# Moving the first image's normalisation to VectorE, sharing its query and key copies between two queues, and splitting expert weights later

## The chip, the cores and the metric

The kernel runs as one program on all 8 cores of one Trainium2 chip. Each core computes 4 of the 32 images by itself. The metric is the device time of the slowest core in microseconds (us). On a core, TensorE (PE), VectorE (DVE), ScalarE (ACT), GpSimd (POOL) and SyncE (SP) run their own instruction lists in order, and meet through semaphores. SP and ACT also issue the DMAs (rows SPq and ACTq).

## The reference, cut to what matters

The network has six parts on images of 32 x 32 pixels and 64 channels. Only the first one, attention in shifted 8 x 8 windows with four heads, and the preparation of weights beside it are touched:

```python
h = _ln(x, ln1_g, ln1_b)                       # layer norm over 64 channels
win = _window_partition(roll(h, (-4, -4)), 8)  # 16 windows of 64 pixels
q, k, v = split(win @ qkv_w + qkv_b, 3)
attn = q @ k.T * hd ** -0.5 + bias + mask
out = softmax(attn) @ v
x = x + window_reverse(out @ proj_w + proj_b)
x = x + gelu(_ln(x, ln2_g, ln2_b) @ fc1_w + fc1_b) @ fc2_w + fc2_b
# then: a gated pair layer, attention over all 1024 pixels,
# a layer of 32 experts (weight1, weight2), attention, a layer of 8 experts
```

## The kernel before

Every float32 matrix product is made of float16 products of high and low halves: x is cut into a high half (rounded) and a low half (the rest), and so are the weights. `ORDER` is a list, written out by hand, of steps per engine: `blocks: norm 0 3` calls step 3 of `norm` for image 0 on that engine, `setup: take 0` a step of the setup stage, `pool: load 2` a step of the stage of 32 experts. An engine executes its list strictly in order, so a wait of one step holds all steps behind it on that engine.

For image n of the first part the steps are:

- `norm n 0` sum and centred values (DVE), square (ACT); `norm n 1` sum of squares (DVE), reciprocal root (POOL, L104); `norm n 2` the product with it (`norm_apply`, L111), the high half (ACT, L117) and the low half (`cut_low`, L125). Before, L111 and L125 run on POOL for all images. POOL also adds the bias row of the projection (`add_row`, L699).
- `norm n 3` eight transposes into windows (PE, L160) and their copy to `xT` (DVE, L150); `norm n 4` the products for queries and keys (PE, L397 and L398, into two PSUM banks), their high half (ACT, L620) and their low half (DVE, L526).
- `lay_image` copies both halves by DMA within the on-chip memory into the layouts `qg` (queries) and `km` (keys) that the scores read: 2 + 4 transfers from the high half, 1 + 2 from the low half. Before, all nine go through SP (L473, L478). The semaphore `laid` counts them.
- `norm n 7` the products for the values (PE, L770, L771) after the low half is taken, and their copies `vf` (ACT, L628, semaphore `v_taken`).
- Four chunks c of `score n c` (PE, L790, L797) and the negative maximum (DVE, L531), `shift n c` (PE, L803) and the exponential (ACT, L637), `turn n c` (PE, L816) and its copy `pt` (ACT, L643), `weigh n c` (PE, L835); `windows n 0`, `windows n 1` the division (DVE, L537, L539) and the high half of the result (ACT); `merge n` the projection and the residual (DVE, L550).

`score n 0` waits for `v_taken` to reach min(n + 2, 4) when n > 0: the scores of image 1 use banks 0 and 1, which the values of image 2 pass through, so they wait for `norm 2 7` on ACT.

The experts' weights come in 12 pieces through a ring of two staging buffers: `load c` (ACT's queue, L1430) may start when VectorE has made the low half of piece c - 2; `weights c` waits on ACT for the landing and makes the high half (L1435); `weights c` on DVE makes the low half (L1291):

```python
def load(c):
    elif c >= STAGED:
        act.wait_ge(weights_cut, c - STAGED + 1)
    act.dma_start(net.staged[0:rows, c % STAGED], ...)
def weights(c):
    act.wait_ge(net.piece_loaded[c % STAGED], 16 * (c // STAGED + 1))
    nc.scalar.activation(high, piece, ACT.Copy).then_inc(weights_high, 1)
```

The setup stage feeds the small weights through PE (`feed j`, L357) into the banks of `FED_BANKS`, and ACT and DVE split them there (`take j`, L268, L269, L320, L321); `bias` splits the relative position bias (L329, L330), `join` waits for the late part of the weights (L310), `pairs` prepares rows for later parts (L336 to L344).

Of the kernel before, what the change touches and what calls it, by code (L numbers as in the profile page):

```python
# [210 lines left out]
def stage_setup(net, d, k):  # L211
# [11 lines left out]
    FED_BANKS = (0, 1, 2, 6, 7, 6)  # L223
# [177 lines left out]
def stage_blocks(net):  # L401
# [67 lines left out]

    def sync(sp):  # L470
        def lay(n, p, src, q_parts, k_parts):
            for part in q_parts:
                sp.dma_start(qg[2 * HD * part:2 * HD * part + 2 * HD, p], src[0:C, :]).then_inc(laid, 16)  # L473
            for a in range(2):
                pair = C + 2 * HD * a
                for part in k_parts:
                    to = 2 * HD * part + HD * a
                    sp.dma_start(km[to:to + HD, p, :, a, :], src[pair:pair + 2 * HD, :]).then_inc(laid, 16)  # L478
# [24 lines left out]
        return {"mask": mask, "start": start}  # L503

    def vector(dve):
# [103 lines left out]
    def scalar(act):  # L609
# [75 lines left out]
        return {"norm": norm, "shift": shift, "turn": turn_p, "windows": windows, "wide": wide, "gate": gate,  # L685
                "last": last}

    def gpsimd(pool):
# [12 lines left out]
        def norm(n, step):  # L701
# [5 lines left out]
            if step == 2:  # L707
                norm_apply(nc, ln1, n + 1, wn, nc.gpsimd)
                cut_low(nc, ln1, n + 1, wn, wn["xn"], nc.gpsimd, C - 1)
                if first(n):  # L710
                    pool.wait_ge(net.rows_loaded, 16)
# [1178 lines left out]
def stage_route(net, d):  # L1890
# [268 lines left out]
    def tensor(pe):  # L2159
# [266 lines left out]
        pool: load 2, weights 1  # L2426
        blocks: shift 0 0, norm 2 2, shift 0 1, turn 0 0
        pool: weights 2
        blocks: shift 0 2, turn 0 1, norm 1 7
# [109 lines left out]
        blocks: start, norm 0 1, norm 0 2, norm 1 1, norm 1 2, norm 2 1, norm 2 2, windows 0 1, norm 3 1, norm 3 2  # L2539
# [271 lines left out]
```

## Time and profile before

| what | us |
|---|---|
| median of 3 runs (lowest, highest) | 391.6 (390.79, 392.4) |
| the profiled execution | 390.59 |
| its span on the slowest core, core 5 | 388.8 |
| the spans of the other cores | 384.9 to 387.5 |
| busy in the span of core 5: PE, DVE, ACT, POOL | 300.1, 299.0, 280.4, 240.8 |

The span runs from the first to the last instruction of a core. The profile of a core lists each instruction with its start and duration, and for an engine that was idle, what released it. The largest shares of the chain that ended last are PE 44%, DVE 21%, ACT 12% and POOL 10%, spread over many lines of at most 3% each. PEclk is the granted clock of TensorE: 1.0 is 2.4 GHz, 0.5 is 1.2 GHz; it stands at 1.00 too before the first change is recorded.

### The profile page before, as it was taken

To read this page: it belongs to the slowest core of one execution; us is meant where nothing else is said; L and a number is where in the kernel's file an instruction comes from. 1 tells how busy PE (TensorE), PEld (TensorE's weight loads), DVE (VectorE), ACT (ScalarE), POOL (GpSimd) and SP (SyncE) were. 2 spreads that over 40 slices of the span, in tenths; PEclk is the share of its full clock that TensorE was granted. 3 is DMA by queue.
4 is the path that set the end of the run, shared out by engine and by line. 5 is a ranking of instruction groups with operands and counts; after the bars stand their busy time and mean duration, and the time that the engine had idled before them with its cause. 6 is when DMAs were issued, how large, how long until landed. Compare 5 with 4: busy or idle time off the path is not lost.

```text
span 388.8 us, 10354 instructions; the slowest of 8 cores (384.9 to 388.8 us)
## 1 busy us (share of the span) xinstructions
PE 300.1 (77%) x4296; PEld 217.5 (56%) x4296; DVE 299.0 (77%) x567; ACT 280.4 (72%) x463; POOL 240.8 (62%) x193
## 2 busy tenths in 40 slices
PE   2359888687774568898999984669999999986661
PEld 1136555354543434685876872248987888982310
DVE  6667994879768266868369897899898898779896
ACT  2345876979585387968598943538898888968983
POOL 7652362161966959657386314225479999997974
PEclk9986996999997699999899995989999999999997
DMA  5655323101100120102010100001000000000001
GB/s 141 141 116 110 106 60 74 45 19 56 58 2 2 24 59 2 29 2 81 2 29 2 30 17 0 23 7 42 3 3 15 3 16 3 2 4 0 30 27 54
DMA packets 7977, 13.97 MB, mean 36 GB/s; under 512 B 1940, under 2 KB 3289, under 8 KB 7930
## 3 DMA queue, kind: packets, MB, share of 16 engines
q1 hardware_dynamic: 5900, 8.54, 9.3%
q10 hardware_dynamic: 2030, 4.76, 4.5%
q8 instruction: 34, 0.56, 0.6%
q14 instruction: 13, 0.11, 0.1%
HBM read 6.74 MB, written 1.05 MB: 20 GB/s over the span
## 4 chain that ended last, share of the span: by engine, by line
PE 44%; DVE 21%; ACT 12%; POOL 10%; issue 7%; DMA 4%; ACTq 1%; SPq 0%; DVEq 0%
PE banks L1155 3%; PE banks L1859 3%; PE banks L1861 3%; POOL work_rstd L104 3%; PE banks L139 2%; PE banks L1832 2%; ACT f_mixed_s L2116 2%; POOL work_hl L125 2%; PE banks L835 2%; DMA su_bias_f<-in_rpb_dram 2%; PE banks L816 2%; DVE work_xT L150 2%; PE banks L1874 1%; POOL a_prl L1761 1%; PE banks L1878 1%
## 5 line engine op out<-in xcount | busy, mean ns | idle before, releaser
L1761 POOL TENSOR_TENSOR a_prl<-a_pr,a_prh 128x896 f16<-128x896 f32 x32 | 60.6, 1912 | 25.8 <-ACT a_prh L1742 25.5
L104 POOL TENSOR_TENSOR work_rstd<-work_ss,nhalf 128x8 f32<-128x8 f32 x28 | 49.2, 1757 | 41.5 <-DVE work_ss L98 41.5
L1688 DVE TENSOR_REDUCE a_nmax<-banks 128x1 f16<-128x1024 f32 x32 | 39.1, 1221 | 2.2 <-PE banks L1832 1.2
L1085 ACT ACTIVATE a_ex<-banks,shift 128x1024 f32<-128x1024 f32 x32 | 34.7, 1108 | 6.2 <-PE banks L1142 5.9
L1737 ACT ACTIVATE a_pr<-banks 128x1024 f32<-128x1024 f32 x32 | 32.3, 1022 | 7.0 <-PE banks L1861 6.2
L125 POOL TENSOR_TENSOR work_hl<-work_xn,work_hl 128x504 f16<-128x504 f32 (+1 forms) x18 | 21.2, 1176 | 22.9 <-ACT work_hl L117 22.9
L1859 PE MATMUL banks<-a_qx,a_kh 128*128 128x128 f16 x256 | 32.2, 222 | 0.4 <-DVE a_qm L1692 0.4
L1861 PE MATMUL banks<-a_qm,a_kl 128*128 128x128 f16 x256 | 32.2, 222 | 0.0
L92 ACT ACTIVATE work_sq<-held 128x512 f32<-128x512 f32 x28 | 17.6, 629 | 18.6 <-DVE held L85 9.7
L1050 DVE TENSOR_TENSOR a_exl<-a_ex,a_exh 128x1024 f16<-128x1024 f32 x20 | 26.5, 1347 | 5.0 <-ACT a_exh L1092 5.0
L1742 ACT ACTIVATE a_prh<-a_pr 128x896 f16<-128x896 f32 x32 | 29.8, 950 | 0.4
L139 PE MATMUL banks<-half_consts,work_hl 128*128 128x128 f16 x224 | 19.5, 239 | 11.8 <-POOL work_hl L125 7.6
L1141 PE MATMUL banks<-work_xT 128*128 128x512 f16 x64 | 24.5, 383 | 4.2 <-DMA a_xTb<-work_xT 1.7
L1859 PEld LDWEIGHTS banks<-a_qx,a_kh 128*128 128x128 f16 x256 | 25.3, 99 | 3.9 <-DVE a_qm L1692 2.8
L1861 PEld LDWEIGHTS banks<-a_qm,a_kl 128*128 128x128 f16 x256 | 25.5, 99 | 0.9 <-issue 0.2
L139 PEld LDWEIGHTS banks<-half_consts,work_hl 128*128 128x128 f16 x224 | 15.5, 108 | 16.9 <-issue 9.5
L1142 PE MATMUL banks<-work_xT,a_xTb 128*128 128x512 f16 x64 | 24.5, 383 | 0.0
L150 DVE COPY work_xT<-banks 128x1024 f16<-128x1024 f16 x24 | 16.4, 685 | 10.4 <-PE banks L139 10.3
L1879 PE MATMUL banks<-a_vl,a_prh 128*128 128x66 f16 x224 | 23.9, 192 | 0.0
L1878 PE MATMUL banks<-a_vh,a_prh 128*128 128x66 f16 x224 | 23.9, 194 | 0.0
L1155 PEld LDWEIGHTS banks<-xn,a_ex 128*128 128x128 f32 x192 | 23.0, 192 | 1.5 <-ACT a_ex L1085 0.5
L111 POOL TENSOR_TENSOR work_xn<-held,work_rstd 128x512 f32<-128x512 f32 x22 | 22.9, 1042 | 1.4
(281 smaller groups left out, 1127.9 us busy)
## 6 DMA issues: line engine op xcount, KB each, us to landing
staged<-in_experts_dram ACTq DMA_DIRECT2D x8, 256.0 KB, 3.8
staged<-in_experts_dram ACTq DMA_DIRECT2D x4, 512.0 KB, 3.6
tokens<-in_x_dram SPq DMA_DIRECT2D x4, 256.0 KB, 7.1
bl_qg<-qk_high SPq DMA_DIRECT2D x8, 128.0 KB, 3.2
bl_km<-qk_high SPq DMA_DIRECT2D x16, 64.0 KB, 2.9
a_xTb<-work_xT SPq DMA_DIRECT2D x8, 128.0 KB, 2.4
out_dram<-tokens SPq DMA_DIRECT2D x4, 256.0 KB, 2.1
bl_qg<-qk_low SPq DMA_DIRECT2D x4, 128.0 KB, 3.3
```

The costliest lines, as they stand in the source:

```text
L104: nc.gpsimd.tensor_tensor(w["rstd"], w["ss"], nhalf, ALU.pow).then_inc(ln["rstd"], 1)
L125: engine.tensor_tensor(w["hl"][:, :, low:low + n], x[:, :, 0:n], w["hl"][:, :, high:high + n], ALU.subtract).then_inc(ln["pair"], 1)
L139: last = nc.tensor.transpose(bank[:, g * P:(g + 1) * P], w["hl"][:, g, 0:2 * C], ident16)
L1085: nc.scalar.activation(exps(at), ps_s[:, m % 2], ACT.Exp, bias=shift[:]).then_inc(exped, 1)
L1155: return nc.tensor.matmul(outs[ha][:, g], e[:, P * g:P * g + P], xn1[ha][:, m], start=m == 0 and g in FRESH[ha], stop=False, skip_group_ch ...
L1688: nc.vector.tensor_reduce(nmax[:, g, C:C + 1], ps_a, AX.X, ALU.max, negate=True).then_inc(maxed, 1)
L1737: nc.scalar.activation(pr[:, g % RING], ps_s[:, g % 2], ACT.Exp).then_inc(exped, 1)
L1742: nc.scalar.activation(prh[:, g % RING], pr[:, g % RING, 0:P * SPLIT], ACT.Copy).then_inc(high, 1)
L1761: nc.gpsimd.tensor_tensor(prl[:, r], pr[:, r, 0:P * SPLIT], prh[:, r], ALU.subtract).then_inc(low, 1)
L1859: nc.tensor.matmul(out, kh[h][:, keys], qx[h][:, queries], start=True, stop=False, skip_group_check=True)
L1861: last = nc.tensor.matmul(out, kl[h][:, keys], qm[h][:, queries], start=False, stop=True, skip_group_check=True)
L1878: nc.tensor.matmul(out, high_j, vh[h][:, j], start=False, stop=False, skip_group_check=True)
```

## The change

Six edits, all of them at the first image and the weight pieces 0 to 4:

1. Image 0's `norm_apply` and `cut_low` go from POOL to DVE, and on DVE `norm 0 1` goes ahead of `scale`, `norm 0 2` and `norm 0 5` ahead of `norm 1 0`, `take 1` and `bias` behind `norm 0 3`. POOL adds image 0's bias row behind image 1's steps.
2. Feed 1 goes to bank 3 instead of bank 1, and image 0's `norm 0 4` on PE waits for `take 0` alone.
3. Image 0's three query copies and one low key copy go from SP to ACT's queue (`lay 0 0`, `lay 0 1`).
4. `score 0 0` stands ahead of `norm 1 4` on PE.
5. The high halves of the pieces 0, 1 and 2 on ACT and the low halves of 0 to 2 on DVE are made later.
6. `load 2`, `load 3` and `load 4` are issued later.

```diff
-    FED_BANKS = (0, 1, 2, 6, 7, 6)
+    FED_BANKS = (0, 3, 2, 6, 7, 6)
@@ def sync
-            lay(n, p, high, (0, 2), (0, 1))
+            if not first(n):
+                lay_queries(sp, p, high, (0, 2))
+            lay_keys(sp, p, high, (0, 1), (0, 1))
             sp.wait_ge(low_taken, n + 1)
-            lay(n, p, low, (1,), (2,))
+            if not first(n):
+                lay_queries(sp, p, low, (1,))
+            lay_keys(sp, p, low, (2,), (0,) if first(n) else (0, 1))
@@ def vector: norm
+            if step == 2 and first(n):
+                norm_apply(nc, ln1, n + 1, wn)
+            if step == 5 and first(n):
+                cut_low(nc, ln1, n + 1, wn, wn["xn"], n=C - 1)
@@ def scalar
+        def lay(n, low_half):
+            if low_half:
+                act.wait_ge(low_taken, n + 1)
+                lay_queries(act, n % 2, low, (1,))
+                lay_keys(act, n % 2, low, (2,), (1,))
+            else:
+                act.wait_ge(high_taken, n + 1)
+                lay_queries(act, n % 2, high, (0, 2))
@@ def tensor: norm
-                    pe.wait_ge(net.weights_cut, 2)
+                    pe.wait_ge(net.weights_cut, 1)
@@ ORDER, tensor
-        blocks: norm 1 4, score 0 0, score 0 1, shift 0 0, ...
+        blocks: score 0 0, norm 1 4, score 0 1, shift 0 0, ...
```

On ACT, in the softmax of image 0 (`bl_att`: exponential, `bl_pt`: copy of the turned weights, `bl_vf`: values, `w_99<-staged`: high half of a piece, `staged<-in_experts_dram`: load). Before, from the values of image 1 to the values of image 2:

```order
L628 ACTIVATE bl_vf<-banks 64x2x16
L1430 DMA staged<-in_experts_dram 64x1024 [waits f2_weights_cut]
L643 ACTIVATE bl_pt<-banks 128x512 [waits bl_weighed,bl_p_turned]
L1430 DMA staged<-in_experts_dram 64x1024 [waits f2_weights_cut]
L637 ACTIVATE bl_att<-banks 128x512 [waits bl_p_turned,bl_shifted]
L643 ACTIVATE bl_pt<-banks 128x512 [waits bl_weighed,bl_p_turned]
L620 ACTIVATE qk_high<-banks 128x1024 [waits bl_laid,bl_qk_projected]
L92 ACTIVATE work_sq<-held 128x8x64 [waits norm0_centred]
L117 ACTIVATE work_hl<-bl_on 128x8x64 [waits cut0_normed]
L1435 ACTIVATE w_99<-staged 64x1024 [waits piece_loaded1]
L1435 ACTIVATE w_99<-staged 64x1024 [waits piece_loaded0]
L628 ACTIVATE bl_vf<-banks 64x32x16 [waits bl_weighed,bl_v_projected,bl_v_zeroed]
```

The same stretch of the changed kernel, from right behind the fourth exponential:

```order
L1456 ACTIVATE w_99<-staged 64x1024 [waits piece_loaded1]
L664 ACTIVATE bl_pt<-banks 128x512 [waits bl_weighed,bl_p_turned]
L1451 DMA staged<-in_experts_dram 64x1024 [waits f2_weights_cut]
L632 ACTIVATE qk_high<-banks 128x1024 [waits bl_laid,bl_qk_projected]
L92 ACTIVATE work_sq<-held 128x8x64 [waits norm0_centred]
L1451 DMA staged<-in_experts_dram 64x1024 [waits f2_weights_cut]
L1456 ACTIVATE w_99<-staged 64x1024 [waits piece_loaded0]
L117 ACTIVATE work_hl<-bl_on 128x8x64 [waits cut0_normed]
L1451 DMA staged<-in_experts_dram 64x1024 [waits f2_weights_cut]
L1456 ACTIVATE w_99<-staged 64x1024 [waits piece_loaded1]
L1456 ACTIVATE w_99<-staged 64x1024 [waits piece_loaded0]
L640 ACTIVATE bl_vf<-banks 64x32x16 [waits bl_weighed,bl_v_projected,bl_v_zeroed]
```

Before, the loads of the pieces 4 and 3 (in this order) stand ahead of the fourth exponential, and three high halves come earlier still. Now the loads 2, 3 and 4 and the high halves 1 to 4 all stand between the fourth exponential and the values of image 2.

On DVE, around the fourth maximum of image 0 (`bl_top`) and the two divisions of `windows 0` (`bl_on`). Before:

```order
L1291 TENSOR_TENSOR w_99<-staged,w_99 64x1024 x2
L531 TENSOR_REDUCE bl_top<-banks 128x8
L150 COPY work_xT<-banks 128x1024
L537 RECIPROCAL bl_rinv<-banks 128x16
L539 TENSOR_TENSOR bl_on<-banks,bl_rinv 128x256
L336 TENSOR_TENSOR su_brf<-su_brf 2x64
```

And now, at the same place and, after the line of dots, behind `pairs` (L336 to L344):

```order
L543 TENSOR_REDUCE bl_top<-banks 128x8 x2
L150 COPY work_xT<-banks 128x1024
L549 RECIPROCAL bl_rinv<-banks 128x16
L551 TENSOR_TENSOR bl_on<-banks,bl_rinv 128x256
L1312 TENSOR_TENSOR w_99<-staged,w_99 64x1024 x2
L336 TENSOR_TENSOR su_brf<-su_brf 2x64
...
L549 RECIPROCAL bl_rinv<-banks 128x16
L551 TENSOR_TENSOR bl_on<-banks,bl_rinv 128x256
L538 SCALAR_TENSOR_TENSOR qk_low<-banks,qk_high 128x1024
L98 TENSOR_REDUCE work_ss<-work_sq 128x8
L1312 TENSOR_TENSOR w_99<-staged,w_99 64x1024 x2
```

The low halves of the pieces 0 and 1 now stand between `windows 0 0` and `pairs`, and those of the pieces 2 and 3 behind `windows 0 1`, `norm 2 4` and `norm 3 1`. Before, those of 0 to 2 stood ahead of the fourth maximum, and only that of piece 3 in the last place.

## Rows read from the trace of the kernel before

**Rows 1.** Spans and mean granted clock of three cores.

```profile
core 2: 384.9 us, clock 0.954
...
core 3: 386.1 us, clock 0.937
...
core 5: 388.8 us, clock 0.933
```

**Rows 2.** Timeline of DVE, core 5, 7 to 17 us: start, us, line, tiles, idle before.

```profile
7.52 0.68 DVE L98 TENSOR_REDUCE work_ss<-work_sq 128x8 f32<-128x520 f32 x1
...
14.93 0.68 DVE L150 COPY work_xT<-banks 128x1024 f16<-128x1024 f16 x1
...
16.74 0.22 DVE L310 TENSOR_TENSOR su_wc<-su_wc 65x64 f32<-65x64 f32 x1 [0.34 <-DMA su_wc<-in_weights_dram]
```

**Rows 3.** Timeline of POOL, core 5, 8 to 13 us.

```profile
8.36 1.66 POOL L104 TENSOR_TENSOR work_rstd<-work_ss,nhalf 128x8 f32<-128x8 f32 x1 [1.59 <-DVE work_ss L98]
...
10.10 1.04 POOL L111 TENSOR_TENSOR work_xn<-held,work_rstd 128x512 f32<-128x512 f32 x1
...
11.87 1.14 POOL L125 TENSOR_TENSOR work_hl<-work_xn,work_hl 128x504 f16<-128x504 f32 x1 [0.73 <-ACT work_hl L117]
```

**Rows 4.** Timeline of SP's queue, core 5: issues of image 0's copies.

```profile
18.64 1.30 SPq L473 DMA_DIRECT2D bl_qg<-qk_high  x2
...
23.48 1.21 SPq L478 DMA_DIRECT2D bl_km<-qk_low  x2
```

**Rows 5.** Copies into the keys' tile: from issue to landing.

```profile
DMA to landing us min/median/max: 2.4/3.2/4.2
```

**Rows 6.** Timeline of PE, core 5: first chunk of scores of images 0 and 1.

```profile
28.32 0.58 PE L790 MATMUL banks<-bias_pair,half_consts 128*128 128x512 f16 x1 [3.25 <-issue]
...
48.32 0.39 PE L790 MATMUL banks<-bias_pair,half_consts 128*128 128x512 f16 x1 [0.89 <-ACT bl_vf L628]
```

**Rows 7.** Busy time by window, core 5: PE, PEld, DVE, ACT, POOL, PEclk, DMA share, GB/s.

```profile
22.00:24.00 2.00, 1.64 (x10) 1.13 (x9) 1.43 (x3) 1.84 (x5) 1.66 (x2) 1.00 0.42 113
...
36.00:38.00 2.00, 2.00 (x28) 1.51 (x26) 1.22 (x1) 1.17 (x3) 0.00 (x0) 0.83 0.26 67
...
60.00:62.00 2.00, 2.00 (x14) 0.96 (x10) 1.78 (x3) 1.49 (x2) 1.51 (x2) 0.65 0.00 0
```

**Rows 8.** Timeline of ACT, core 5, 37 to 48 us.

```profile
37.81 0.47 ACTq L1430 DMA_DIRECT2D staged<-in_experts_dram  x1
...
40.92 0.60 ACT L637 ACTIVATE bl_att<-banks 128x512 f32<-128x512 f32 x1
...
45.10 1.99 ACT L1435 ACTIVATE w<-staged 64x1024 f16<-64x1024 f32 x2
...
47.00 1.26 ACT L628 ACTIVATE bl_vf<-banks 64x512 f32<-64x512 f32 x3
```

**Rows 9.** Timeline of DVE, core 5, 40 to 48 us.

```profile
40.45 0.20 DVE L336 TENSOR_TENSOR su_brf<-su_brf 2x64 f32<-2x64 f32 x1
...
43.74 0.26 DVE L537 RECIPROCAL bl_rinv<-banks 128x16 f32<-128x16 f32 x1 [0.43 <-PE banks L835]
...
46.22 1.30 DVE L1291 TENSOR_TENSOR w<-staged,w 64x1024 f16<-64x1024 f32 x1
```

**Rows 10.** Loads of expert pieces: from issue to landing.

```profile
DMA to landing us min/median/max: 3.5/3.8/7.6
```

**Rows 11.** Timelines of ACT, cores 3 and 5: the first exponentials of image 1.

```profile
50.34 1.08 ACT L637 ACTIVATE bl_att<-banks 128x512 f32<-128x512 f32 x2
...
50.55 1.08 ACT L637 ACTIVATE bl_att<-banks 128x512 f32<-128x512 f32 x2
```

**Rows 12.** Timelines of DVE, cores 2, 3, 5: image 1's first residual.

```profile
65.86 0.69 DVE L550 SCALAR_TENSOR_TENSOR tokens<-banks,tokens 128x512 f32<-128x512 f32 x1 [0.80 <-PE banks L391]
...
66.98 0.69 DVE L550 SCALAR_TENSOR_TENSOR tokens<-banks,tokens 128x512 f32<-128x512 f32 x1 [0.81 <-PE banks L391]
...
69.69 0.69 DVE L550 SCALAR_TENSOR_TENSOR tokens<-banks,tokens 128x512 f32<-128x512 f32 x1 [0.81 <-PE banks L391]
```

More of the change, by code:

```diff
@@ L468, in chunk_back, with lay_queries, lay_keys @@
             engine.wait_ge(done, piece_count(n, 4, c - back))
-    def sync(sp):
[L471 to L478, printed above, removed]
+    def lay_queries(engine, p, src, parts):
+        for part in parts:
+            engine.dma_start(qg[2 * HD * part:2 * HD * part + 2 * HD, p], src[0:C, :]).then_inc(laid, 16)
+    def lay_keys(engine, p, src, parts, pairs):
+        for a in pairs:
+            rows = C + 2 * HD * a
+            for part in parts:
+                to = 2 * HD * part + HD * a
+                engine.dma_start(km[to:to + HD, p, :, a, :], src[rows:rows + 2 * HD, :]).then_inc(laid, 16)
+    def sync(sp):
         def lay_image(n, p):
             sp.wait_ge(high_taken, n + 1)
-            lay(n, p, high, (0, 2), (0, 1))
+            if not first(n):
+                lay_queries(sp, p, high, (0, 2))
+            lay_keys(sp, p, high, (0, 1), (0, 1))
             sp.wait_ge(low_taken, n + 1)
-            lay(n, p, low, (1,), (2,))
+            if not first(n):
+                lay_queries(sp, p, low, (1,))
+            lay_keys(sp, p, low, (2,), (0,) if first(n) else (0, 1))
         def lay_mask(p):
@@ L683, in last @@
                 norm_square(nc, ln3, ln3["centred"], n + 1, wl)
-        return {"norm": norm, "shift": shift, "turn": turn_p, "windows": windows, "wide": wide, "gate": gate,
+        return {"norm": norm, "lay": lay, "shift": shift, "turn": turn_p, "windows": windows, "wide": wide, "gate": gate,
                 "last": last}
@@ L707, in norm @@
             if step == 2:
[L708 to L711, printed above, removed]
+                if not first(n):
+                    norm_apply(nc, ln1, n + 1, wn, nc.gpsimd)
+                    cut_low(nc, ln1, n + 1, wn, wn["xn"], nc.gpsimd, C - 1)
+                pool.wait_ge(net.rows_loaded, 16)
                 add_row(t[:, n], t[:, n], "proj")
@@ L2297 @@
         setup: start
-        blocks: start, norm 0 0
+        blocks: start, norm 0 0, norm 0 1
         setup: scale
-        blocks: norm 0 1
-        setup: bias, take 0, take 1
-        blocks: norm 1 0, norm 0 3, norm 1 1
+        blocks: norm 0 2
+        setup: take 0
+        blocks: norm 0 5, norm 1 0, norm 0 3
+        setup: take 1, bias
+        blocks: norm 1 1
         setup: join
         blocks: norm 0 4, norm 2 0, norm 2 1, norm 1 3
-        pool: weights 0
         setup: take 2
-        blocks: score 0 0, norm 3 0, score 0 1, norm 1 4, score 0 2
-        pool: weights 1, weights 2
-        blocks: score 0 3, norm 2 3, windows 0 0
+        blocks: score 0 0, norm 3 0, score 0 1
+        blocks: norm 1 4, score 0 2, score 0 3, norm 2 3, windows 0 0
+        pool: weights 0, weights 1
         setup: pairs
         blocks: windows 0 1, norm 2 4, norm 3 1
-        pool: weights 3
+        pool: weights 2, weights 3
         blocks: merge 0 0, score 1 0, score 1 1, merge 0 1, wide 0 0, score 1 2, score 1 3, wide 0 1
@@ L2415 @@
         blocks: norm 0 0
-        setup: take 0, take 1
+        setup: take 0
+        blocks: norm 0 2
+        setup: take 1
         pool: load 0
-        blocks: norm 0 2, norm 1 0, norm 0 4
-        pool: weights 0
-        blocks: norm 1 2, norm 2 0
+        blocks: norm 1 0, norm 0 4, lay 0 0, norm 1 2, lay 0 1, norm 2 0
         setup: more
@@ L2425 @@
         blocks: norm 1 4
[L2426 to L2429, printed above, removed]
+        blocks: shift 0 0, norm 2 2, shift 0 1, turn 0 0, shift 0 2, turn 0 1, norm 1 7
+        pool: weights 0
+        blocks: turn 0 2, shift 0 3
+        pool: weights 1
+        blocks: turn 0 3
+        pool: load 2
+        blocks: norm 2 4, norm 3 0
+        pool: load 3, weights 2
+        blocks: windows 0 1
         pool: load 4
-        blocks: turn 0 2
-        pool: load 3
-        blocks: shift 0 3, turn 0 3, norm 2 4, norm 3 0, windows 0 1
         pool: weights 3, weights 4
@@ L2538 @@
     "gpsimd": """
-        blocks: start, norm 0 1, norm 0 2, norm 1 1, norm 1 2, norm 2 1, norm 2 2, windows 0 1, norm 3 1, norm 3 2
+        blocks: start, norm 0 1, norm 1 1, norm 1 2, norm 0 2, norm 2 1, norm 2 2, windows 0 1, norm 3 1, norm 3 2
         blocks: wide 0 1, wide 0 2, windows 1 1, wide 0 9, wide 1 1, wide 1 2, gate 0 6, windows 2 1, last 0 1
```

2 lines of the change are left out of this document (1 added, 1 removed).

## The prediction, written before the changed kernel ran

> **What bounds the kernel now.** I read the spans of the cores first, then the timeline of each engine up to 70 us, where every edit lies, then the copies' and the pieces' times to landing. The median is 391.6; the profiled execution took 390.59, 1.0 less, and core 5, whose rows I use, spans 388.8. Differences below are added to the median. The kernel is one long chain across engines: no engine is busy for more than 77% of the span, and a delay near the start reaches the end unchanged. The cores show it: the first residual of image 1 stands at 65.86, 66.98 and 69.69 on cores 2, 3 and 5 [rows 12], and their spans are 384.9, 386.1 and 388.8 [rows 1]. The differences, 1.1 and 2.7, are the same in both. So what counts is when image 1 gets through.
>
> Two points decide that. The first is the start of image 0's scores, at 28.32 after 3.25 of idle PE [rows 6]: they wait for nine copies that SP issues from 18.64 to 24.69 [rows 4]. The second is the start of image 1's scores, at 48.32, released by the copies of image 2's values on ACT (47.00, 1.26 long) [rows 6, 8].
>
> **Part 1: the way to image 0's scores gets 4.4 shorter.** On DVE the sum of squares (7.52) needs only ACT's square and no longer stands behind `scale`: about 0.9 earlier, and POOL's root, 8.36 before, with it, ending at 9.1 instead of 10.0 [rows 2, 3]. Product and low half on DVE take 0.69 each, as the two-input operation of the same size does [rows 12], against 1.04 and 1.14 on POOL [rows 3]. ACT's high half between them now waits for `take 0`, whose feed comes 0.5 later, so the pair is ready at 11.4 instead of 13.0. The copy to `xT` stood at 14.93 [rows 2]; it now comes behind the transposes and image 1's two steps of `norm 1 0` (1.4), at 12.8. That is 2.1 earlier, and so are the products and the high half: SP's first issue goes from 18.64 to 16.5. The low half gains less. `join` stands ahead of it on DVE and waits for a load until 16.74 [rows 2], takes 0.6, and lets the low half run from 17.4 to 18.6, where it ended at 19.9.
>
> Five copies stay on SP, 0.6 to 0.7 each [rows 4]: four from 16.5 to 19.3, the last to 20.0. ACT issues two by 17.8, then stands at image 1's high half until POOL's product (19.2), and issues the other two by 20.4. Before, the last copy was issued from 24.1 and all had landed just ahead of 28.32, 4.1 to 4.2 after, which is the longest landing [rows 5]. By the same 4.1 from 19.8 the scores start at 23.9. Image 0's value copies end at 23.3 and do not hold them.
>
> Here a rule speaks against the second queue. The DMA share in 22 to 24 is 0.42 [rows 7], so the DMA engines have room while SP issues, and issuing binds. "DMA: Bandwidth & Descriptors" of the Trainium skill ("Issuing engines are not separate DMA queues") has DMAs of all issuing engines end up on the same 16 DMA engines, and says that a second issuer saves only the issuing time, usually small beside the transfer. By that rule only the 2.1 of the earlier start would be kept and the sum would be 2.3 higher. I go by the row.
>
> **Part 2: image 0's softmax gives back 1.4 of it.** From first score to fourth exponential it took 40.92 - 28.32 = 12.6 [rows 6, 8], PE being at 1.2 GHz until some time in 36 to 38, where the mean is 0.83 [rows 7]. Now the second projection's four matmuls stand behind the first chunk (4 x 0.43 at 1.2 GHz, 1.7), and `norm 3 0` on DVE waits until about 26.8 for POOL's product of image 2, because POOL now adds two bias rows ahead of its root and product (1.66 and 1.04 [rows 3]). That holds the second maximum by 0.4. If the clock comes back as long after the first score as before, the fourth exponential starts at 37.9 instead of 40.92. With 2.4 GHz from the first score on, ACT and DVE set it, with the values' copies and one high half in the way, and I get 36.0. PE is busy with smaller gaps than before, but before it stayed slow through eight busy microseconds, so I take 37.9. The gain is now 3.0.
>
> **Part 3: the pieces of expert weights cost 8.15.** Call the start of the fourth exponential E. Before, image 1's scores started at E + 7.4 (48.32 - 40.92). Now, step by step:
> - the high half of piece 1 stands behind it on ACT and ends at E + 1.6 (0.5 behind the start of the exponential, then 1.04, half of the row at 45.10 [rows 8]); its low half on DVE, 1.22, ends at E + 2.8;
> - `pairs`, from 40.45 to 43.31, 2.9 long [rows 9], ends at E + 5.7, and `windows 0 1` starts;
> - from there to the low half of the next piece it was 46.22 - 43.74 = 2.48 [rows 9]: piece 2's low half runs from E + 8.15 to E + 9.4, 1.22 to 1.30 long;
> - only then may ACT issue load 4, since the ring has two buffers. It had issued it at 37.81, ahead of E [rows 8]. It lands 3.8 later, the median [rows 10], at E + 13.2;
> - piece 4's high half, 1.04, and the three value copies of image 2, 1.26 [rows 8], end at E + 15.5, and the scores start.
>
> So E + 15.55 against E + 7.4: 8.15 later, of which 3.8 is a landing that nothing hides, because ACT holds the wait in front of the values. Load 2 lands at about E + 5.4 and load 3 at E + 7, neither decides. With E 3.0 earlier, image 1's scores start at 37.9 + 15.55 = 53.4 instead of 48.32: **5.1 later**. The work that left the space ahead of the scores (two high halves, 2.1, two low halves, 2.4) is in this sum.
>
> **Part 4: TensorE's clock, 1.5.** From its last work for image 0 (some E + 9.8, with the transposes for the merge) PE idles 5.7 until E + 15.55. After 3.25 of idle time it ran the first chunk's bias matmul in 0.58, against 0.39 at 48.32 [rows 6]. So image 1's softmax will run at 1.2 GHz at first; before, it had 2.4. What such a stretch costs there: core 5 fell at 60 to 62 (mean 0.65) [rows 7], core 3 did not; they were 0.2 apart at image 1's first exponential and 2.7 at its residual [rows 11, 12], so 2.5. The bounds are 0, if the fall only takes the place of core 5's own, and 4, if the whole softmax runs slow. I take 1.5.
>
> Edits with nothing to pay: the bank of feed 1 is read first by image 0's weighing, far behind `take 1`; POOL has room for the bias row beside what was told.
>
> **Sum.** -4.4 + 1.4 + 8.15 + 1.5 = +6.6; 391.6 + 6.6 = **398.2**.
>
> **Rivals.**
> - *The ring does not decide, and the start's gain stays (faster).* If piece 2's low half were done before ACT asks for load 4, its landing would lie under the division and the low halves, and only one more low half on DVE, 1.2, would be paid: 391.6 - 4.4 + 1.2 = 388.4. It decides when E comes before 48.3 - 15.55 = 32.8, 8.1 earlier than now. For it: PE's matmuls at 2.4 GHz take half. Against it: even then I get 36.0, and the wait is a chain of three engines that no row shortens.
> - *No net change, 391.6.* E near 33 by a full clock and shorter landings (3.5 at least).
> - *The stall breeds more.* The clock costs 4, and load 5 of the next softmax, which the ACT list holds behind a copy that waits for PE, is late too, by up to 1: 391.6 + 5.1 + 5 = 402.
> - *The copies gain only their earlier start*, the case of a transfer bound: 2.3 more than the sum, 400.5. For it: nine copies with only half the issuing time between them crowd the DMA engines. Against it: the share of 0.42 [rows 7] leaves them more than twice the room. It is the case of the rule of the Trainium skill above.
>
> **How the numbers follow.** The forecast has 0.62, the transfer bound 0.08, the worse stall 0.12: together 0.82 slower. No change 0.06, faster 0.12. A difference of 0.5%, 2.0, is about what a measurement of this kernel can tell. The low end is the full clock (-1.9) and no cost in part 4 (-1.5), 394.8, taken down to 393.0 for a shorter landing of the copies and of the load; the high end is the worse stall, 402.5.
>
> **What would show it.** Right: image 0's scores start near 24; the fourth exponential at 36 to 38; ACT idle for several microseconds in front of a piece's high half, released by the load, near 47 to 51; image 1's scores near 53, at 0.5 granted clock; all later marks later by the same amount. Wrong: no idle ACT there, load 4 issued before 43, image 1's scores before 49. Part 1 would be wrong with scores later than 25.5, part 2 if E is outside 35.5 to 39.

## The result: 398.1 us against 391.2, and the profile after

The changed kernel took 398.06 us (median of 4 runs, 396.96 to 399.16), the kernel before 391.2 in the same session (389.36 to 392.4): ratio 1.0191, interval 1.0152 to 1.023. The profiled execution took 399.16. Executions in a slower state of the chip, which any kernel meets now and then, are left out of all ratios and means.

The time is set by the slowest core, and one more fall of the clock on one core moves it. So I also give the middle core: the median of the eight spans of an execution, averaged over a kernel's executions. It is 386.3 to 386.6 for the kernel before (three sessions, 11 to 29 executions each) and 393.3 for the changed one (4 executions): 6.7 to 7.0 later. The standard error of such a mean is 0.1 to 0.3.

The page of the changed kernel, first part (engine, busy time, share of the span, instructions). The busy times and the amount of work tell nothing of the cause, as none of it is extra:

```profile
span 397.4 us, 10354 instructions; the slowest of 8 cores (392.2 to 397.4 us)
...
PE 301.7 (76%) x4296; PEld 217.5 (55%) x4296; DVE 301.5 (76%) x569; ACT 280.6 (71%) x463; POOL 238.5 (60%) x191
```

Spans and clocks of two cores of the changed kernel, the slowest and the one that I read, which answer to [rows 1]:

```profile
core 1: 397.4 us, clock 0.935
...
core 4: 392.4 us, clock 0.938
```

I read core 4, where image 0 lies ready for DVE at 4.54, as it did on core 5 before. Five marks carry the argument: H, ACT's high half of image 0; S, the first score of image 0; E, its fourth exponential; C, the first score of image 1; R0 and R1, the residuals of image 0 and of image 1. R0 falls at the start of image 1's softmax, about when its first exponential runs; R1 is that of [rows 12].

| mark, us | before, core 5 | predicted | after, core 4 | median of the 8 cores, before and after |
|---|---|---|---|---|
| H | 17.59 | 15.5 | 15.44 | 17.5 and 15.9 |
| S | 28.32 | 23.9 | 24.17 | 28.1 and 24.9 |
| E | 40.92 | 37.9 | 38.24 | 40.8 and 38.6 |
| C - E | 7.4 | 15.55 | 15.07 | 7.39 and 15.1 |
| C | 48.32 | 53.4 | 53.31 | 48.2 and 53.8 |
| R0 - C | 2.08 | | 3.37 | 2.09 and 3.37 |
| R0 | 50.40 | | 56.68 | 50.3 and 57.2 |
| span - R1 | 319.1 | same | 319.2 | 319.1 and 319.2 |

The differences of the last column are smaller ahead of E since images land later on half of the cores (below). Behind R1, at 73 to 78 us, the middle of the cores loses nothing more; single cores differ there (318.8 to 320.9).

**Image 0's way.** DVE, core 4, 4 to 17 us (start, duration, instruction, idle before and its releaser):

```profile
6.58 0.69 DVE L98 TENSOR_REDUCE work_ss<-work_sq 128x8 f32<-128x520 f32 x1 [0.69 <-ACT work_sq L92]
...
9.12 0.69 DVE L111 TENSOR_TENSOR work_xn<-held,work_rstd 128x512 f32<-128x512 f32 x1 [0.94 <-POOL work_rstd L104]
...
10.73 0.69 DVE L125 TENSOR_TENSOR work_hl<-work_xn,work_hl 128x504 f16<-128x504 f32 x1
...
12.77 0.69 DVE L150 COPY work_xT<-banks 128x1024 f16<-128x1024 f16 x1
```

These are the prediction's numbers to a tenth: 0.9 earlier at the sum of squares, 0.69 for each of the two products, `xT` at 12.77 for 12.8 [rows 2, 3].

SP's queue on core 4, its copies of image 0:

```profile
16.49 2.88 SPq L481 DMA_DIRECT2D bl_km<-qk_high  x4
19.42 0.84 SPq L481 DMA_DIRECT2D bl_km<-qk_low  x1
```

PE, core 4, at S:

```profile
24.17 0.59 PE L811 MATMUL banks<-bias_pair,half_consts 128*128 128x512 f16 x1 [1.29 <-ACT bl_vf L640]
```

DMA of core 4 from 15 to 24 us (copies by tile, KB each, median us to landing):

```profile
bl_km<-qk_high SPq DMA_DIRECT2D x4, 64.0 KB, 3.8
...
bl_km<-qk_low ACTq DMA_DIRECT2D x1, 64.0 KB, 4.2
bl_km<-qk_low SPq DMA_DIRECT2D x1, 64.0 KB, 4.7
```

The PE row names the value copies as releaser, but these had ended at 23.25, 0.9 earlier. SP's last copy went out at 19.42 and landed 4.7 later, at 24.12, and the weights of the first chunk were loaded at 24.14. So the copies still decide.

**ACT, core 4, from E to C** (ACTq: DMA issue), against [rows 8]:

```profile
38.24 0.59 ACT L658 ACTIVATE bl_att<-banks 128x512 f32<-128x512 f32 x1
38.71 1.05 ACT L1456 ACTIVATE w<-staged 64x1024 f16<-64x1024 f32 x1
...
41.04 0.75 ACTq L1451 DMA_DIRECT2D staged<-in_experts_dram  x1
...
43.31 1.06 ACT L1456 ACTIVATE w<-staged 64x1024 f16<-64x1024 f32 x1 [1.23 <-DMA staged<-in_experts_dram]
...
47.55 0.48 ACTq L1451 DMA_DIRECT2D staged<-in_experts_dram  x1
48.07 1.06 ACT L1456 ACTIVATE w<-staged 64x1024 f16<-64x1024 f32 x1 [2.87 <-DVE w L1312]
51.03 1.06 ACT L1456 ACTIVATE w<-staged 64x1024 f16<-64x1024 f32 x1 [1.91 <-DMA staged<-in_experts_dram]
52.00 1.26 ACT L640 ACTIVATE bl_vf<-banks 64x512 f32<-64x512 f32 x3
```

DVE of the same core:

```profile
39.79 1.22 DVE L1312 TENSOR_TENSOR w<-staged,w 64x1024 f16<-64x1024 f32 x1 [0.82 <-ACT w L1456]
...
43.83 0.25 DVE L549 RECIPROCAL bl_rinv<-banks 128x16 f32<-128x16 f32 x1
...
46.30 1.22 DVE L1312 TENSOR_TENSOR w<-staged,w 64x1024 f16<-64x1024 f32 x1
```

and PE of the same core, against [rows 6]:

```profile
45.72 0.20 PE L791 MATMUL banks<-wa,work_xT 128*128 128x64 f16 x1 [2.96 <-DVE qk_low L538]
...
53.31 0.61 PE L811 MATMUL banks<-bias_pair,half_consts 128*128 128x512 f16 x1 [5.27 <-ACT bl_vf L640]
```

The chain is read from the bottom. PE waits for the value copies; these end at 53.26 and stand on ACT behind the high half of piece 4; it waits for its load, which was issued at 47.55 and used at 51.03, 3.5 later; the load waited on ACT for DVE's low half of piece 2 (46.30 to 47.52); that stood behind `pairs` and `windows 0 1`. ACT is idle for 1.2, 2.9 and 1.9 on the way.

**The clock.** Windows of core 4 (us, then busy time and instructions of PE, PEld, DVE, ACT, POOL, then granted clock, DMA share, GB/s):

```profile
44.00:46.00 2.00, 0.28 (x10) 0.28 (x11) 1.97 (x4) 1.00 (x2) 0.73 (x1) 1.00 1.07 183
46.00:48.00 2.00, 2.00 (x39) 1.62 (x35) 1.48 (x2) 0.00 (x0) 2.00 (x2) 0.64 0.98 139
...
54.00:56.00 2.00, 2.00 (x26) 1.22 (x25) 1.04 (x2) 1.42 (x3) 0.00 (x0) 0.50 0.00 0
56.00:58.00 2.00, 1.53 (x16) 0.63 (x13) 1.63 (x3) 0.99 (x3) 0.00 (x0) 0.80 0.00 0
```

TensorE goes to 1.2 GHz behind the first idle stretch (2.96 long, to 45.72), stays there through the second (5.27) and comes back in 56 to 58. The first chunk's bias matmul takes 0.61 instead of 0.39 [rows 6], and R0 comes 3.37 after C instead of 2.09 on every one of the eight cores.

### The profile page after: what moved, and what is told of

Read it like the earlier page. It is cut to its first block, busy times and chain, and to the rows that moved or that the text cites. A ratio compares the mean times of both kernels' runs of the same rounds, so it can differ in the third digit from the quotient of the medians.

```text
span 397.4 us, 10354 instructions; the slowest of 8 cores (392.2 to 397.4 us)
## 1 busy us (share of the span) xinstructions
PE 301.7 (76%) x4296; PEld 217.5 (55%) x4296; DVE 301.5 (76%) x569; ACT 280.6 (71%) x463; POOL 238.5 (60%) x191
## 4 chain that ended last, share of the span: by engine, by line
PE 42%; DVE 22%; ACT 13%; POOL 10%; issue 7%; DMA 5%; ACTq 0%; SPq 0%; DVEq 0%; POOLq 0%
POOL work_rstd L104 3%; PE banks L1176 3%; PE banks L1880 3%; PE banks L1882 3%; PE banks L139 3%; PE banks L1853 2%; ACT f_mixed_s L2137 2%; POOL work_hl L125 2%; DMA tokens<-in_x_dram 2%; DMA staged<-in_experts_dram 2%; DVE work_xT L150 2%; PE banks L1895 1%; POOL a_prl L1782 1%; PE banks L1899 1%; POOL work_xn L111 1%
## 5 line engine op out<-in xcount | busy, mean ns | idle before, releaser
L125 POOL TENSOR_TENSOR work_hl<-work_xn,work_hl 128x504 f16<-128x504 f32 (+1 forms) x17 | 19.9, 1170 | 25.7 <-ACT work_hl L117 25.7
L92 ACT ACTIVATE work_sq<-held 128x512 f32<-128x512 f32 x28 | 17.6, 630 | 18.5 <-DVE held L85 9.6
L139 PE MATMUL banks<-half_consts,work_hl 128*128 128x128 f16 x224 | 19.4, 238 | 12.3 <-POOL work_hl L125 8.1
L139 PEld LDWEIGHTS banks<-half_consts,work_hl 128*128 128x128 f16 x224 | 15.3, 107 | 17.4 <-issue 10.0
L1900 PE MATMUL banks<-a_vl,a_prh 128*128 128x66 f16 x224 | 23.9, 192 | 0.0
L1899 PE MATMUL banks<-a_vh,a_prh 128*128 128x66 f16 x224 | 23.9, 194 | 0.0
L1901 PE MATMUL banks<-a_vh,a_prl 128*128 128x66 f16 x224 | 23.8, 192 | 0.0
```

The costliest lines, as they stand in the source:

```text
L125: engine.tensor_tensor(w["hl"][:, :, low:low + n], x[:, :, 0:n], w["hl"][:, :, high:high + n], ALU.subtract).then_inc(ln["pair"], 1)
L139: last = nc.tensor.transpose(bank[:, g * P:(g + 1) * P], w["hl"][:, g, 0:2 * C], ident16)
L1899: nc.tensor.matmul(out, high_j, vh[h][:, j], start=False, stop=False, skip_group_check=True)
```

## The experiments

The theory: load 4 waits on ACT for the buffer that piece 2 holds, nothing hides its landing, and the values of image 2 stand behind it; a slow clock is paid on top; the first part of the change gains for itself. The rivals: the later scores come from the first part (queues, order on PE), or the clock is the cost. Kernels e1 to e4 ran beside the kernel before at 390.23, e5 to e8 at 390.63, e9 and e10 at 390.71; I compare ratios to it, and the middle core as defined above. Marks are read from each kernel's profiled execution.

### e1: the weights back, the rest of the change kept

```diff
@@ ORDER, vector
+        pool: weights 0
         setup: take 2
-        blocks: norm 1 4, score 0 2, score 0 3, norm 2 3, windows 0 0
-        pool: weights 0, weights 1
+        blocks: score 0 0, norm 3 0, score 0 1, norm 1 4, score 0 2
+        pool: weights 1, weights 2
+        blocks: score 0 3, norm 2 3, windows 0 0
...
@@ ORDER, scalar
         blocks: norm 1 4
...
+        pool: load 2, weights 1
+        blocks: shift 0 0, norm 2 2, shift 0 1, turn 0 0
+        pool: weights 2
+        blocks: shift 0 2, turn 0 1, norm 1 7
         pool: load 4
+        blocks: turn 0 2
+        pool: load 3
+        blocks: shift 0 3, turn 0 3, norm 2 4, norm 3 0, windows 0 1
```

> The changed kernel with the pieces 0 to 4 (loads, high and low halves) back in the places of the kernel before; everything else of the change stays. Theory (the ring of two buffers put a load in front of the values of image 2): from the fourth exponential of image 0 to image 1's first score 7.4 us again instead of 15.1, no fall of the clock ahead of it, and the earlier start is kept: 387.5 to 389.5 us. Rival (the copies on two queues or the normalisation on VectorE bring nothing in the end): 391. Rival (the rest of the change costs too): above 392.5.

388.73 us, ratio 0.9962 (0.9949 to 0.9976), middle core 384.7. C - E is 7.39 on all eight cores and R0 - C 2.09. ACT on its core 0, where the last high halves wait for nothing:

```profile
36.11 0.47 ACTq L1451 DMA_DIRECT2D staged<-in_experts_dram  x1
...
38.20 0.60 ACT L658 ACTIVATE bl_att<-banks 128x512 f32<-128x512 f32 x1
...
42.38 1.99 ACT L1456 ACTIVATE w<-staged 64x1024 f16<-64x1024 f32 x2
44.27 1.26 ACT L640 ACTIVATE bl_vf<-banks 64x512 f32<-64x512 f32 x3
```

So the late weights cost 2.3% (1.0191 against 0.9962), 9 us, and the rest of the change is a gain. But a small one: R0 stands 3.0 earlier than before, 47.3 against 50.3, and only 1.5 arrives at the end. Some of it is lost at the clock again. Windows of core 0, 58 to 66 us:

```profile
58.00:60.00 2.00, 0.76 (x10) 0.57 (x10) 1.97 (x2) 1.58 (x3) 1.18 (x2) 1.00 0.46 100
60.00:62.00 2.00, 2.00 (x14) 0.99 (x14) 1.86 (x2) 1.99 (x3) 0.00 (x0) 0.51 0.58 135
62.00:64.00 2.00, 2.00 (x36) 1.73 (x33) 0.00 (x0) 0.81 (x2) 0.00 (x0) 0.63 0.23 55
```

R1 - R0 can be taken apart. On all cores of e1 whose clock stays at 1.00 between R0 and R1 (four of eight) it is 16.18 plus ACT's wait for the load of piece 5 (0.17 to 0.96), to within 0.02; on the other four, where the mean clock is 0.91, it is 1.5 to 1.6 more. Before, six cores have 16.18 plus the wait, and two have 1.5 and 2.3 more (core 5: wait 0.85, clock 0.82, R1 - R0 19.29). So in the median R1 - R0 is 17.6 in e1 and 16.7 before, and 0.9 of the gain goes there. Another 0.9 goes behind R1, where some cores fall again, as core 4 of e1 at 90 us (its span - R1 is 320.9, that of core 0 is 318.8):

```profile
90.00:92.00 2.00, 2.00 (x47) 1.81 (x42) 1.08 (x5) 1.23 (x2) 1.63 (x1) 0.62 0.03 8
```

### e2: the late weights alone

The kernel before with the table rows of the pieces 0 to 4 as in the change, the reverse of e1.

> The kernel before with only the late places of the pieces 0 to 4. Theory: 15.1 us from the fourth exponential to image 1's first score, the clock at half there, the fourth exponential itself at most 1 us earlier than before: 399 to 401 us, slower than the whole change. Rival (the late places only hurt because the first image has become earlier): 391 to 395.

399.91, ratio 1.0241 (1.0222 to 1.026), middle core 395.6. C - E is 15.1 to 15.4 on seven cores (16.9 on the eighth), R0 - C 3.37 on all. With e1, the two parts nearly add: +2.4% and -0.4% give +2.0%, the whole +1.9%.

### e3: the values of image 2 ahead of the ring

```diff
@@ ORDER, scalar
         blocks: windows 0 1
+        blocks: norm 2 7
         pool: load 4
         pool: weights 3, weights 4
-        blocks: norm 2 7
```

> The changed kernel with one step moved: ScalarE takes the values of image 2 ahead of load 4 and the high halves of pieces 3 and 4. Theory: image 1's first score comes some 11 us behind the fourth exponential instead of 15.1, the landing of load 4 (3.8 us) is then in front of image 1's first exponential, at 16.5 us instead of 18.5: 395 to 397 us. Rival (the low halves of pieces 0 and 1 ahead of the division decide, not the load): 398, with the first score still near 15 us.

395.85, ratio 1.0139 (1.0122 to 1.0156), middle core 392.3. ACT of its core 4:

```profile
46.66 0.60 ACT L640 ACTIVATE bl_vf<-banks 64x512 f32<-64x512 f32 x1 [2.06 <-PE banks L796]
46.95 0.48 ACTq L1451 DMA_DIRECT2D staged<-in_experts_dram  x1
...
50.31 1.06 ACT L1456 ACTIVATE w<-staged 64x1024 f16<-64x1024 f32 x1 [1.30 <-DMA staged<-in_experts_dram]
```

C - E falls from 15.1 to 10.3, so 4.8 of the 7.7 was ACT's place behind the ring, as the theory has it. The other 2.9 is DVE's: with the low halves of the pieces 0 and 1 ahead of it, `pairs` starts 2.8 after E, where it stood 0.5 ahead of E [rows 8, 9], and image 2's low half, for which PE's values wait, stands behind `pairs`. But the end gains only 2.0, the middle core 1.0. The high half of piece 4 now stands, with its wait, ahead of the exponentials of image 1, and the clock is at 0.50 through that whole softmax (46 to 56 on core 4): R0 - C is 4.4 to 5.0, R1 - R0 19.0. A wait taken from one consumer was handed to the next. R0 - C grows by 1.5 against the changed kernel and R1 - R0 by 2.2, in the medians.

### e4: keep TensorE busy in the two gaps

33 matmuls of 512 columns into a bank that nobody reads, 12 ahead of `norm 2 7` and 21 ahead of `score 1 0`, the rest as changed.

```diff
@@ ORDER, tensor
-        blocks: norm 2 7, merge 0 0, score 1 0, ...
+        blocks: busy 12, norm 2 7, merge 0 0, busy 21, score 1 0, ...
```

> The changed kernel with 33 matmuls more on TensorE (12 ahead of image 2's values, 21 ahead of image 1's scores, all into a bank that nobody reads), which fill the idle time in front of image 1's scores. They change no result. Theory of part 4 (the clock costs 1.5): granted clock 1.00 at image 1's scores, 2.1 us instead of 3.4 from them to the first residual, 396 to 397 us in all. Rival (the clock costs nothing in the end): 398. Rival (the extra matmuls delay the scores): 399 or more.

395.66, ratio 1.0164 (1.0106 to 1.0223), middle core 392.1. Windows of its core 1 in the same stretch:

```profile
50.00:52.00 2.00, 2.00 (x11) 0.94 (x10) 1.96 (x1) 0.02 (x2) 1.03 (x1) 1.00 0.33 106
...
54.00:56.00 2.00, 1.74 (x32) 1.11 (x33) 0.95 (x2) 1.93 (x6) 0.00 (x0) 1.00 0.04 8
```

C - E is unchanged (14.9 to 15.3) and R0 - C back at 2.09: the clock costs 1.28 up to R0, and nothing before C. The middle core gains the same at the end, 1.2 (392.1 against 393.3). The ratio can't tell it, 1.0164 against 1.0191, because one of the four executions took 400.19, with one core at 398.4 and the others at 392.8 or less. On four cores of the profiled execution R1 - R0 is 18.1, where the clock falls later instead.

### e5: e1 with all nine copies on SP's queue

```diff
@@ def sync
-            if not first(n):
-                lay_queries(sp, p, high, (0, 2))
+            lay_queries(sp, p, high, (0, 2))
...
@@ ORDER, scalar
-        blocks: norm 1 0, norm 0 4, lay 0 0
+        blocks: norm 1 0, norm 0 4
```

> Kernel of e1 (388.7 us) with all nine copies of image 0 on SyncE's queue again. Theory (issuing binds): image 0's first score comes 10.7 us behind the high half as before the change, not 8.7; that and the total are 1.5 to 2.5 us later than e1, 390 to 391. Rival (the transfers bind, as the rule of the Trainium skill on issuing engines would have it): within 0.5 us of e1.

389.54, ratio 0.9978 (0.996 to 0.9996), against 0.9962 of e1; the intervals overlap. The middle core is 385.9 against 384.7, 1.2 later. The two profiled executions have H at the same place on core 0 (16.69 and 16.68), which makes the queues comparable there. S, on PE, in e5:

```profile
27.17 0.59 PE L809 MATMUL banks<-bias_pair,half_consts 128*128 128x512 f16 x1 [3.03 <-issue]
```

and in e1:

```profile
25.43 0.58 PE L811 MATMUL banks<-bias_pair,half_consts 128*128 128x512 f16 x1 [1.27 <-ACT bl_vf L640]
```

The last copy goes out at 23.2 with one queue and at 20.66 with two, 2.5 earlier, but S moves by 1.74. The rest is in the copies' landing, core 0, e5:

```profile
20.00:22.00 2.00, 1.13 (x20) 0.91 (x18) 1.88 (x2) 0.63 (x1) 1.28 (x2) 1.00 0.59 138
22.00:24.00 2.00, 2.00 (x10) 1.20 (x10) 1.30 (x3) 1.40 (x3) 2.00 (x2) 1.00 0.51 109
```

and e1:

```profile
20.00:22.00 2.00, 1.11 (x21) 0.89 (x19) 1.87 (x2) 0.67 (x2) 1.25 (x2) 1.00 1.11 168
22.00:24.00 2.00, 2.00 (x10) 1.23 (x10) 1.30 (x3) 1.37 (x3) 2.00 (x2) 1.00 1.01 126
```

The DMA share goes from 0.59 and 0.51 to 1.11 and 1.01, and S comes 4.0 after the last issue with one queue, 4.8 with two. The high halves' key copies land in 2.9 with one queue and in 3.8 with two (medians). So issuing did bind, and with two queues the DMA engines were full and the landings grew.

### e6: e1 with image 0's product and low half on POOL again

```diff
@@ ORDER, vector
-        blocks: start, norm 0 0, norm 0 1
+        blocks: start, norm 0 0
         setup: scale
-        blocks: norm 0 2
-        setup: take 0
-        blocks: norm 0 5, norm 1 0, norm 0 3
+        blocks: norm 0 1
+        setup: bias, take 0, take 1
+        blocks: norm 1 0, norm 0 3, norm 1 1
...
```

> Kernel of e1 with image 0's product and low half on GpSimd again and VectorE's first steps in the order of before. Theory of part 1: the high half of image 0 comes 1.2 to 2.1 us later than in e1 on cores whose first image landed at the same time, the total 1 to 2 us more, 389.7 to 390.7. Rival (the earlier pair only waits elsewhere): within 0.5 us of e1.

391.2, ratio 1.002 (0.9996 to 1.0043), 0.0058 over e1: 2.3 us, and 2.4 in the middle core (387.1), more than the 1 to 2 expected. From image to H it takes 11.7 to 14.2, median 12.4, against 10.8 in e1, so the 1.6 by which H moved pays in full. What the rest is, the marks don't show: the profiled execution was the fastest of ten.

### e7: e1 with the second projection ahead of image 0's scores

```diff
@@ ORDER, tensor
-        blocks: score 0 0, norm 1 4, score 0 1, ...
+        blocks: norm 1 4, score 0 0, score 0 1, ...
```

> Kernel of e1 with image 1's projection ahead of image 0's first score, as before the change. Theory: the first score comes about 1.5 us later, the first exponential at the same distance as before (2.85 us), so the fourth exponential moves by less than 0.5 us either way: 388.2 to 389.2. Rival (scores first is worth its whole lead): 390 or more.

387.67, ratio 0.9936 (0.9907 to 0.9965), 0.0026 below e1; the intervals overlap, but the middle core is 383.7, 1.1 earlier. It was expected near e1. S comes 0.8 later, as four matmuls (4 x 0.43) stand ahead of it, half of them in time in which PE waited; but E comes 11.1 to 12.2 after S on seven cores instead of 12.8 to 14.2, and E is no later (37.6 against 37.9, medians). So that edit of the change moved S earlier and not E. Where e7's gain at the end comes from is not shown: in the one profiled execution only one core has the fall of the clock between R0 and R1, in e1's four have it.

### e8: e1 with load 5 right behind the values of image 2

```diff
@@ ORDER, scalar
         blocks: norm 2 7
+        pool: load 5
         setup: take 3, take 4
         blocks: shift 1 0, shift 1 1, norm 3 2, turn 1 0
-        pool: load 5
```

> Kernel of e1 with load 5 issued right behind the values of image 2 instead of behind the first copy of image 1's softmax, the same kind of wait one softmax later. Theory (a load in front of ScalarE's next copy holds the softmax and lets the clock fall near 60 us): ScalarE no longer waits for piece 5, TensorE's idle time of some 0.9 us there goes, image 1's residual comes 0.8 to 2.5 us earlier: 386.3 to 388. Rival (other waits take its place): within 0.5 us of e1.

388.14, ratio 0.9931 (0.9898 to 0.9963), an interval that overlaps e1's; the middle core is 383.4, 1.3 earlier. ACT on core 1:

```profile
48.10 0.48 ACTq L1451 DMA_DIRECT2D staged<-in_experts_dram  x1
...
56.06 1.05 ACT L1456 ACTIVATE w<-staged 64x1024 f16<-64x1024 f32 x1
```

The high half of piece 5, which waited for its load on every core in e1 (0.17 to 0.96), waits no more. R1 - R0 is 16.17 or 16.18 on all eight cores, and between R0 and R1 the granted clock stays at 1.00 on all of them. In e1, with those waits of less than a microsecond, the clock fell on four cores and not on the other four, and the length of the wait does not tell which: core 0 (above) has a wait of 0.41 and falls, core 5 one of 0.96 and does not.

### e9: the changed kernel, low half of piece 2 ahead of `norm 2 4`

```diff
@@ ORDER, vector
-        blocks: windows 0 1, norm 2 4, norm 3 1
-        pool: weights 2, weights 3
+        blocks: windows 0 1
+        pool: weights 2
+        blocks: norm 2 4, norm 3 1
+        pool: weights 3
```

> The changed kernel with the low half of piece 2 on VectorE directly behind the second division, ahead of image 2's low half and image 3's sum of squares. Theory (chain: low half of piece 2, load 4, landing 3.8, high half of piece 4, values, scores): image 1's first score comes 1.5 to 1.9 us earlier after the fourth exponential, 13.2 to 13.6 instead of 15.1, and the total 1.5 to 2 us earlier than the changed kernel, near 396. Rival (image 2's low half, now 1.2 us later, is what the scores wait for): 15 us or more, 398 or more.

395.62, ratio 1.0132 (1.0105 to 1.0159), middle core 392.3. ACT, core 0 (E at 37.51):

```profile
45.10 0.48 ACTq L1451 DMA_DIRECT2D staged<-in_experts_dram  x1
45.62 1.06 ACT L1456 ACTIVATE w<-staged 64x1024 f16<-64x1024 f32 x1 [1.14 <-DVE w L1312]
49.05 1.06 ACT L1456 ACTIVATE w<-staged 64x1024 f16<-64x1024 f32 x1 [2.37 <-DMA staged<-in_experts_dram]
50.01 1.25 ACT L640 ACTIVATE bl_vf<-banks 64x512 f32<-64x512 f32 x3
```

Load 4 goes out at E + 7.6 instead of E + 9.3, and C - E is 13.7 to 14.5 instead of 15.1: moving one instruction on DVE moves the issue on ACT, and the landing eats a part (3.95 here, 3.5 above), so that less arrives than the 1.5 to 1.9 expected. The middle core gains 1.0, as C does. The time gains 2.3 (0.0059), because the slowest core does: 394.0 against 396.3, means over the executions. In the profiled ones the two cores with R1 - R0 of 19.4 and 19.7 are gone; some cores now have the clock back earlier (R0 - C 2.1 to 3.4). That this makes the difference is likely, and not shown apart.

### e10: e7 and e8 together

> Kernel of e1 with both load 5 early (e8) and image 1's projection ahead of image 0's scores (e7). If the two gains are of different waits they add in part: from image 0's residual to image 1's 16.2 us on every core, fourth exponential as in e7, 386 to 387.5 us, a ratio to the kernel before of 0.988 to 0.992. If both are the same clock fall avoided twice: 387.7 as e7 alone.

386.31, ratio 0.9883 (0.9857 to 0.9908), middle core 382.7: **1.2% faster than the kernel before and 3% faster than the changed one.** R1 - R0 is 16.17 or 16.18 on all cores with the clock at 1.00, as in e8, and E is where e7 had it (37.8 and 37.6, medians).

## Why the prediction was right, and where its terms were off

The forecast was 398.2, which is 6.6 over its base of 391.6; the result is 398.06, 6.9 over the 391.2 of its session. The four terms show in the trace with their signs, and the large one, Part 3, is shown by experiments. That the total agrees to 0.3 is in part luck: over the eight cores Part 1 gained 1.2 less than forecast and Part 2 gave back 0.9 less, and the two misses nearly cancel. By parts:

- **Part 1, -4.4.** Between two cores whose images landed alike it is -4.15 (28.32 to 24.17). The edit on DVE came out to the tenth (H -2.15), and pays 2.3 at the end (e6). The copies were costed by a landing of 4.1; it was 4.7. The second queue was therefore taken for too much: 1.74 at S for 2.5 of issuing (e5). The steps from queue to queue were right: the last issue at 19.4 for a predicted 19.8. The low half ran 0.9 earlier than told (16.50 for 17.4 in the working), which changed nothing, as SP issued until then. Over all cores S gains 3.2, because of the images' landing below.
- **The rule on issuing engines.** The DMA share of 0.42 in 22 to 24 [rows 7] had spoken for issuing, and the rival in which only the earlier start is gained was to cost 2.3 more. That window is a quiet one. Its neighbours on the same core show 0.77, with SP's copies alone, and 1.06, with a load of weights beside them (issued at 22.7):

```profile
20.00:22.00 2.00, 2.00 (x36) 1.85 (x37) 1.81 (x2) 0.20 (x2) 1.85 (x2) 1.00 0.77 177
...
24.00:26.00 2.00, 1.02 (x4) 0.32 (x4) 1.96 (x3) 0.79 (x2) 1.92 (x2) 1.00 1.06 211
```

So the room was less than the "more than twice" of the prediction. "DMA: Bandwidth & Descriptors" of the Trainium skill ("Issuing engines are not separate DMA queues") says that the DMAs of all issuing engines run on the same 16 DMA engines, and that a second issuer saves the issuing time alone, usually small beside the DMA. e5 agrees with its first half, since the share went to 1.11 and 0.8 of the 2.5 came back as longer landings, and differs with "usually small": 1.7 of it was kept at S. At the end the ratios (0.9962 and 0.9978) give 0.6, which their intervals can't tell from 0 or from 1.5; the middle core gives 1.2.
- **Part 2, +1.4.** On core 4 E - S is 14.07 against 12.60, +1.5. The cause is the projection behind the first chunk: the first exponential comes 4.56 after S instead of 2.85, 1.7 more, which is the 4 x 0.43 of the working. The second cause, 0.4 for DVE held up by POOL's two bias rows, was not there: DVE's second maximum on core 4 waited for PE, by 0.44. e7 takes the projection out again: 11.1 to 12.2 on seven cores. The eight cores fall into two groups, 12.5 to 12.75 and 14.1 to 14.4, by the chunk with which TensorE is at 2.4 GHz again: on core 1 its second `shift` matmul takes 0.39, on core 4 it still takes 0.61. By medians the part is +0.55.
- **Part 3, +8.15.** Measured 7.7. Piece 2's low half at E + 8.06 for E + 8.15, load 4 at E + 9.3 for E + 9.4; the load took 3.5 until its use, not 3.8, and that is most of the difference, with 0.1 to 0.2 of rounding in the steps. e1 and e2 take the term out and put it in alone (7.39 and 15.1 or more), e3 and e9 change two of its links. This is shown.
- **Part 4, +1.5.** The clock costs 1.28 up to R0, and 1.2 in the middle core's span (e4). Between R0 and R1 nearly nothing is added: R1 - R0 is 16.18 plus the wait for load 5 plus 0.1 on six cores, and 2.3 to 2.4 more on two, as core 5 had it before. The estimate of 2.5 from cores 3 and 5 was such a fall, 2.3, and a wait longer by 0.2; what the change did was another fall, ahead of R0. The clock had also fallen one gap earlier than told, behind the 2.96 before `norm 2 7`; the prediction saw only the gap before the scores.
- **The rivals.** The ring did decide, since E fell to 38, not to 32.8. The stall did not breed more: R0 - C grew by 1.28, and ACT waited 0.2 to 1.1 for load 5, as before (0.2 to 0.9). It does breed where the values go first (e3). What no rival named is that the first part's gain would itself be worth less at the end than at R0 (e1: 3.0 and 1.5), because the clock falls on more cores, between R0 and R1 and behind R1. The premise that a delay near the start reaches the end unchanged holds for the median of the cores of the changed kernel (span - R1 319.1 and 319.2), and not for e1, where span - R1 is 0.9 longer.

Open: what decides on which cores the clock falls, and why e5's loss of 1.74 at S is 1.2 in the middle core and 0.6 to 0.8 in the slowest. The two kernels differ in the clock near 60 us too, core by core, and one profile of each cannot part the two. The second edit, the bank of feed 1, was not tested apart.

## What to carry to other kernels

On an in-order engine a DMA issue inherits every wait in front of it, and whatever stands behind its consumer inherits the landing. So before moving a load, name the buffer that it needs, the instruction that frees it and its neighbours, and ask what stands behind the first use: here loads that moved behind the fourth exponential, with their high and low halves, cost 9 us, though no work was added. When a stall is removed, look at the clock of the matrix engine in the next stage before booking the gain. And test the parts of a change apart: here the first and the third edit were worth keeping (2.4 and 1.2 in the middle core), the kernel was 1.1 better without the fourth, and the last two hid all of that. Where the slowest of eight cores is the metric, look at the middle core too: it told differences of 1 us that the ratios left open.

## What the runs showed of the hardware

**The first image is ready for DVE between 4.5 and 8.4 us**, differently on each core and in each execution; DVE ends a memset at about the same time (4.6 on core 4), so that some may have landed earlier. DVE of core 1, changed kernel:

```profile
8.37 0.69 DVE L79 TENSOR_REDUCE work_sum<-tokens 128x8 f32<-128x512 f32 x1 [3.76 <-DMA tokens<-in_x_dram]
```

Before, image to H took 11.6 to 13.1, as other loads and `scale` stood in the way; now it is 10.7 to 10.9 on seven cores, so that a late image arrives one for one at H. Core 1 was the slowest core of that execution, 397.4, which is 4.1 over the middle one. Of this 1.6 stands at R0, from the image; the other 2.5 is its fall of the clock between R0 and R1 with the wait for load 5. A shorter chain lays the metric of the slowest core open to the spread of the images.

**A short wait can cost the clock.** In e1 ACT waited 0.2 to 1.0 for a load, and the clock fell near 60 us on four of eight cores; in e8 and e10, without that wait, on none of sixteen. On core 0 of e1 PE's longest idle stretches in the 10 us before the fall at 60.1 were 0.48 (to 55.01) and 1.12 (to 59.89). A fall costs 1.5 there (mean clock 0.91 between R0 and R1) or 2.3 (0.82, core 5 of the kernel before). Filling gaps with unread matmuls held the clock (e4), at no cost at C.

**Two queues of small copies filled the DMA engines.** Nine copies of 64 and 128 KB gave a share of 0.5 to 0.6 from one queue and 1.0 to 1.1 from two (e5, e1, 20 to 24 us), and the scores started 4.8 after the last issue instead of 4.0. In the kernel before, one queue gave 0.77 by itself in 20 to 22, and 1.06 with a load of weights beside it in 24 to 26.
